# Loads by need, a prologue by channel halves, and attention's first tile beside the last pair's end

## What was changed

The loads are split by what needs them: the convolution taps and W1 first on the SyncE queue, x, identity and small columns on ScalarE's queue, the tables after the weights, and the feed-forward weights only after the first pair's C rows. In the prologue the sigmoid, softplus, delta and du are made for half 0 and half 1 apart, delta and du of half 0 on VectorE. TensorE gets matmuls whose results nothing reads (`warm`: 10, 8 and 6). In the first pair ScalarE's decays, turns and products and TensorE's products stand in another order. The first tile's q and k products, their rotation and squares stand ahead of the last pair's variance and norm, as do the 24 small products of the feed-forward biases, which were in the prologue. The order of the buffers in SBUF is changed so that the first tiles' inputs are free early. The diff, cut to its core:

```diff
-        first_list = [
-            (xin[:], x_pairs[0]), (ident[:], a["c_ident"]), (w1[:], a["L0_attn_W1"]), (b1[:], a["L0_attn_b1"]),
-            (cw[:], a["L0_attn_conv_w"].rearrange("(c p) k -> p c k", p=128)), (cb[:], a["L0_attn_conv_b"]),
-            (cwb, a["L0_attn_conv_w"].partition_broadcast(128)),
+        taps_list = [(cwb, a["L0_attn_conv_w"].partition_broadcast(128)), (w1[:], a["L0_attn_W1"])]
+        x_list = [(xin[:], x_pairs[0]), (ident[:], a["c_ident"])]
+        bias_list = [
+            (cw[:], a["L0_attn_conv_w"].rearrange("(c p) k -> p c k", p=128)), (b1[:], a["L0_attn_b1"]), (cb[:], a["L0_attn_conv_b"]),
         ]
-        FIRST_LOADED = 16 * len(first_list)
...
         @block.sync
         def _(sp):
-            for dst, src in first_list:
-                sp.dma_start(dst, src).then_inc(first_loaded, 16)
+            for dst, src in taps_list:
+                sp.dma_start(dst, src).then_inc(taps_loaded, 16)
             for dst, src in load_list:
                 sp.dma_start(dst, src).then_inc(weights, 16)
-            for dst, src in ffn_list:
-                sp.dma_start(dst, src).then_inc(ffn_loaded, 16)
+            for dst, src in table_list:
+                sp.dma_start(dst, src).then_inc(tables, 16)
 
             def x_load(n):
...
@@ -414,11 +434,13 @@
 
             x_load(1)
             c_spread(0)
+            for dst, src in ffn_list:
+                sp.dma_start(dst, src).then_inc(ffn_loaded, 16)
             for i in range(2, PAIRS):
                 x_load(i)
                 c_spread(i - 1)
             c_spread(PAIRS - 1)
-            sp.wait_ge(x_done, PAIRS)
+            sp.wait_ge(xt_ps, PAIRS)
 
             def two_blocks(l, t):
...
@@ -432,8 +454,11 @@
             def shifted_rows(l, t):
 
                 A, A0, n, j = ATT, counted(ATT_PER_LAYER, l), t // XB, t % XB
-                if l > 0 and j == 0:
-                    sp.wait_ge(FF["x_updated"], PAIRS * l - PAIRS + n + 1)
+                if j == 0:
+                    if l > 0:
+                        sp.wait_ge(FF["x_updated"], PAIRS * l - PAIRS + n + 1)
+                    else:
+                        sp.wait_ge(x_done, n + 1)
                 if t >= XB:
                     sp.wait_ge(A["v_made"], A0["v_made"] + t - XB + 1)
                 sp.dma_start(hT[:, j, :], xT[:, 2 * n + j // 2, 3 + 128 * (j % 2):131 + 128 * (j % 2)]).then_inc(h_loaded[j], 16)
@@ -442,7 +467,8 @@
                 for t in range(-7, TILES):
                     if t + 7 < TILES:
                         shifted_rows(l, t + 7)
-                    if t == -4 and l == 0:
+                    if t == -3 and l == 0:
+                        sp.wait_ge(x_done, PAIRS)
                         sp.dma_start(x0T[0:64], xT[0:64, :, 3:S + 3]).then_inc(x0_saved, 16)
                         sp.dma_start(x0T[64:128], xT[64:128, :, 4:S + 4]).then_inc(x0_saved, 16)
...
@@ -456,8 +482,13 @@
 
         @block.tensor
         def _(pe):
-            pe.wait_ge(first_loaded, FIRST_LOADED)
             pe.wait_ge(consts_p, 1)
+            def warm(count):
+                for k in range(count):
+                    nc.tensor.matmul(pB[:, 1, 1, 0:128], ones_mean[:], ones_mean[:], start=True, stop=True)
+
+            warm(10)
+            pe.wait_ge(x_first, X_FIRST)
 
...
@@ -570,8 +605,12 @@
                         b_rows(i, q + 1)
                     elif not last:
                         b_rows(i + 1, 0)
+                    if q == 1 and first:
+                        skip_rows(i, 0)
+                        skip_rows(i, 1)
                     if q == 1 and not last:
                         u_rows(i + 1, 0)
+                    if q == 1 + first and not last:
                         u_rows(i + 1, 1)
                     if q == 3 and not last:
                         u_rows(i + 1, 2)
...
@@ -612,26 +648,23 @@
 
 
             transposes(0)
-            pe.wait_ge(taps_ready, 1)
             for part in range(2 * NH):
+                if part < 2:
+                    pe.wait_ge(taps_ready, 2 * part + 2)
                 u_rows(0, part)
+            warm(8)
             pe.wait_ge(weights, LOADED)
-            pe.wait_ge(consts_v, 1)
+            pe.wait_ge(wx_ready, 1)
             xp_rows(0)
             dt_rows(0)
-            pe.wait_ge(ffn_loaded, FFN_LOADED)
-
-            for l in range(DEPTH):
-                for c in range(2 * NC):
-                    w = CW[c % NC]
-                    c0 = 128 * (c % NC) + HID * (c // NC)
-                    k = 2 * NC * l + c
-                    mm = nc.tensor.matmul(pY[0:w, 0, k:k + 1], F[l]["w1"][:, c0:c0 + w], F[l]["lb"][:], start=True, stop=True)
-            mm = nc.tensor.matmul(pY[:, 0, 2 * NC * DEPTH:2 * NC * DEPTH + 1], less_mean[:], bo[:], start=True, stop=True)
-            mm.then_inc(b1_ps, 1)
+            pe.wait_ge(columns, COLUMNS)
+            pe.wait_ge(wo_less, 1)
+            nc.tensor.matmul(pY[:, 0, 0:1], less_mean[:], bo[:], start=True, stop=True).then_inc(bo_ps, 1)
+            pe.wait_ge(first_exp, 1)
+            bT_rows(0)
+            warm(6)
             b_rows(0, 0)
             pe.wait_ge(sp_a, 1)
-            bT_rows(0)
             turn_du(0, 0)
             pe.wait_ge(bT_copied, 1)
             pairs(pe, step)
@@ -639,12 +672,6 @@
             sum_states(PAIRS - 1, NQ - 2)
             sum_states(PAIRS - 1, NQ - 1)
             pe.wait_ge(gate_e, PAIRS)
-            out_rows(PAIRS - 1)
-            variance_rows(PAIRS - 1)
-            pe.wait_ge(x_done, PAIRS)
...
@@ -777,10 +804,27 @@
                         mm = nc.tensor.matmul(pE[:], f["wo"][:, c, :], oT[:, c, :], start=(c == 0), stop=(c == HP - 1))
                     mm.then_inc(A["projected"], 1)
 
+                def state_space_end():
+
+                    pe.wait_ge(ffn_loaded, FFN_LOADED)
+                    pe.wait_ge(scan, NQ * PAIRS)
+                    qk_rows(0, 0)
+                    out_rows(PAIRS - 1)
+                    for l in range(DEPTH):
+                        for c in range(2 * NC):
+                            w = CW[c % NC]
+                            c0 = 128 * (c % NC) + HID * (c // NC)
+                            k = 2 * NC * l + c
+                            mm = nc.tensor.matmul(pY[0:w, 0, k:k + 1], F[l]["w1"][:, c0:c0 + w], F[l]["lb"][:], start=True, stop=True)
+                    mm.then_inc(b1_ps, 1)
+                    variance_rows(PAIRS - 1)
+                    pe.wait_ge(x_done, PAIRS)
+                    pe.wait_ge(tabs, 1)
+
                 def step(i):
...
@@ -869,9 +915,14 @@
 
         @block.scalar
         def _(act):
+            for dst, src in x_list:
+                act.dma_start(dst, src).then_inc(x_first, 16)
+            for dst, src in bias_list:
+                act.dma_start(dst, src).then_inc(biases, 16)
+            for dst, src in column_list:
+                act.dma_start(dst, src).then_inc(columns, 16)
...
@@ -983,14 +1034,20 @@
 
             def step(i, first, last):
                 for q in range(NQ):
-                    if q == 0:
+                    if q == 0 and not first:
                         duT_copy(i, 0)
                     if q == 1 and not last:
                         x_copy(i + 1)
+                    if q == 1 and first:
+                        decay(i, 2)
+                    if q == 1 and not first:
+                        decay(i, 4)
                     if q == 1:
-                        decay(i, 4)
                         duT_copy(i, 1)
                         products(i, 0)
+                    if q == 1 and first:
+                        decay(i, 3)
+                        decay(i, 4)
                     if q == 2 and not first:
                         skip_scaled(i, 0)
                     if q == 2:
...
@@ -1041,21 +1098,43 @@
                         decay(i + 1, 3)
 
             x_copy(0)
-            act.wait_ge(weights, LOADED)
+            act.wait_ge(columns, COLUMNS)
             nc.scalar.activation(nA[:], nA[:], ACT.Exp).then_inc(a_exp, 1)
-            u_sigmoid(0, True)
+            act.wait_ge(first_conv, 1)
+            nc.scalar.activation(usg[:, 0, :], pW[:, 0, :], ACT.Exp, scale=-1.0, bias=nub[:, 0:1]).then_inc(first_sig, 1)
+            act.wait_ge(first_sig, 1)
+            nc.scalar.activation(usg[:, 0, :], usg[:, 0, :], ACT.Ln, bias=one[:]).then_inc(first_sig, 1)
+            act.wait_ge(first_sig, 2)
...
+            act.wait_ge(first_dt, 1)
+            nc.scalar.activation(sp_m[:, 0, :], pW[:, 0, :], ACT.Relu, bias=bdt[:, 0:1])
+            nc.scalar.activation(sp_l[:, 0, :], pW[:, 0, :], ACT.Abs, bias=bdt[:, 0:1]).then_inc(first_exp, 1)
+            act.wait_ge(first_exp, 1)
+            nc.scalar.activation(sp_l[:, 0, :], sp_l[:, 0, :], ACT.Exp, scale=-1.0).then_inc(first_exp, 1)
+            act.wait_ge(first_exp, 2)
+            nc.scalar.activation(sp_l[:, 0, :], sp_l[:, 0, :], ACT.Ln, bias=one[:]).then_inc(first_sp, 1)
```

(160 more changed lines are left out.)

36 lines of the change are left out of this document (10 added, 26 removed).

## The program it belongs to

```python
gate = sigmoid(x @ W2 + b2)
u = sigmoid(causal_conv(x @ W1 + b1, conv_w, conv_b))          # 4 taps
xp = u @ x_proj_w                                              # 64 + 16 + 16 columns
delta = softplus(xp[..., :64] @ dt_proj_w + dt_proj_b)
h = exp(delta * A) * h + delta * B * u                         # scan over the rows, per channel and state
y = sum_n(h * C) + u * D_skip
x = layernorm(x + (y * gate) @ Wo + bo)
for l in range(2):                                             # shift: half of the channels one row back
    q, k, v = split(shift(x) @ wqkv[l])                        # q, k: unit length, scales, rotary
    x = x + local_attention(q, k, v) @ wo[l]
    h = layernorm(shift(x)) * lg[l] + lb[l]
    a, g = split(h @ w1[l] + b1[l])
    x = x + (a * gelu(g)) @ w2[l] + b2[l]
x = layernorm(x_after_first_block + x)
```

## Baseline

| what | value |
|---|---|
| time, median of 3 runs (range) | 1214.01 us (1213.08 to 1214.91) |
| profiled execution: its time, its span | 1212.8 us, 1211.0 us |
| granted TensorE clock, mean | 0.973 of full speed |
| busy: TensorE, VectorE, ScalarE, GpSimd | 91%, 79%, 74%, 74% of the span |
| u of the first pair ready (end of ScalarE L895) | 22.42 us |
| split of B of the first pair on GpSimd (L1527 to L1538) | 26.47 to 31.23 us |
| delta by softplus, then du of half 0 (ScalarE L910 to GpSimd L1553) | 30.20 to 37.56 us |
| last state-space product on TensorE (L550) ends | 462.06 us |
| norm of the last pair ends (VectorE L1251) | 471.11 us |

### Its profile

One profiled execution on the slowest core, in us unless ns is written; L12 is line 12 of the kernel. 1 busy time (PEld: TensorE's weight loads), 2 busy tenths in 40 slices (PEclk: granted clock), 3 DMA queues, 4 the chain that ended last, 5 costly groups with the idle time before them and its releaser, 6 DMA issues. The chain is left out here.

```text
span 1211.0 us, 23426 instructions
## 1 busy us (share of the span) xinstructions
PE 1104.9 (91%) x8014; PEld 617.1 (51%) x8014; DVE 955.0 (79%) x979; ACT 895.1 (74%) x2228; POOL 900.6 (74%) x762
## 2 busy tenths in 40 slices
PE   5899999999999885799999998998799999997995
PEld 2444545455454442456666665433466666665442
DVE  3799999999999993888888885244888888885255
ACT  2888898898989761588888888422588888888443
POOL 1699999999999973899888895001899888895601
PEclk8799999999999898999999999999999999999998
DMA  6321313223131203111001000000111001100002
GB/s 191 137 93 56 123 49 126 75 73 117 32 139 49 91 1 62 45 26 28 18 24 26 24 23 11 9 0 0 29 26 28 23 19 26 26 21 11 1 1 70
DMA packets 41727, 58.31 MB, mean 48 GB/s; under 512 B 7386, under 2 KB 28612, under 8 KB 41668
## 3 DMA queue, kind: packets, MB, share of 16 engines
q1 hardware_dynamic: 41668, 57.57, 15.9%
HBM read 40.51 MB, written 2.36 MB: 35 GB/s over the span
## 5 line engine op out<-in xcount | busy, mean ns | idle before, releaser
L1234 DVE TENSOR_TENSOR_SCAN hb<-dA,pB 128x1024 f32<-128x1024 f32 x128 | 290.6, 2282 | 14.4 <-PE pB L531 9.1
L1567 POOL TENSOR_TENSOR hb<-hb,csb 128x1024 f32<-128x1024 f32 x104 | 244.2, 2363 | 16.2 <-DVE hb L1234 16.1
L1600 POOL TENSOR_TENSOR qk<-t 128x1024 f32<-128x1024 f32 x64 | 151.2, 2362 | 110.2 <-DVE t L1353 110.2
L550 PE MATMUL pY<-hb,ident 128*128 128x512 f32 x464 | 222.0, 597 | 4.2 <-POOL hb L1565 4.1
L1112 ACT ACTIVATE P<-P,less 128x128 f32<-128x128 f32 x512 | 198.1, 392 | 1.4 <-DVE less L1374 1.4
L939 ACT ACTIVATE dA<-delta,nA 128x510 f32<-128x510 f32 x256 | 164.5, 708 | 25.7 <-DVE hb L1234 22.4
L1628 POOL TENSOR_TENSOR P<-P,rs 128x1024 f32<-128x1024 f32 x64 | 121.4, 1897 | 55.0 <-DVE rs L1389 54.8
L686 PE MATMUL pA<-wqkv,hT 128*128 128x512 f32 x256 | 128.6, 627 | 28.7 <-ACT qk_sq L1085 21.4
L550 PEld LDWEIGHTS pY<-hb,ident 128*128 128x128 f32 x464 | 84.6, 191 | 82.6 <-issue 69.8
L1623 POOL TENSOR_TENSOR qk<-qk,rn 128x1024 f32<-128x1024 f32 x64 | 121.8, 1903 | 5.0
L1225 DVE TENSOR_TENSOR pB<-du,pB 128x1024 f32<-128x1024 f32 x80 | 96.9, 1211 | 8.7 <-PE pB L534 4.3
(11 more groups left out here) (166 smaller groups left out, 2508.0 us busy)
## 6 DMA issues: line engine op xcount, KB each, us to landing
csb<-c_rows SPq DMA_DIRECT2D x64, 512.0 KB, 3.8
Vm<-V SPq DMA_DIRECT2D x64, 128.0 KB, 2.4
hT<-xT SPq DMA_DIRECT2D x64, 64.0 KB, 1.8
xin<-in_L_attn_x SPq DMA_DIRECT2D x8, 256.0 KB, 4.3
x0T<-xT SPq DMA_DIRECT2D x2, 1024.0 KB, 11.4
out<-rows SPq DMA_DIRECT2D x8, 256.0 KB, 3.6
wqkv<-in_L_ffn_wqkv SPq DMA_DIRECT2D x2, 768.0 KB
w1f<-in_L_ffn_w SPq DMA_DIRECT2D x2, 341.0 KB
```

The lines of the kernel that those rows point to most:

```text
L550: mm = nc.tensor.matmul(pY[:, q // NG, :], ident[:], hb[HB[q]][:, k, :], start=False, stop=(q % NG == NG - 1 and k == states - 1), skip_gr ...
L1234: nc.vector.tensor_tensor_scan(hb[HB[q]][:].rearrange("p k t -> p (k t)"), dA[q % NDA][:].rearrange("p k s t -> p (k s t)"), pB[:, q % 2]. ...
L1567: nc.gpsimd.tensor_tensor(state[:], state[:], csb[:, q % NG], ALU.mult).then_inc(hc_done, 1)
L1600: nc.gpsimd.tensor_tensor(qk[j][:], t1[j % 2][:], t2[j % 2][:], ALU.add).then_inc(A["qk_rotated"], 1)
```

## On the chip

Run time went down by 1.5%.

| kernel | median (range) of the runs | ratio to before, 95% interval |
|---|---|---|
| before | 1214.46 us (1213.08 to 1215.19) | |
| changed | 1195.06 us (1191.95 to 1198.92) | 0.9846 (0.9816 to 0.9875) |

The change saves 19.4 us. The profiled execution of the changed kernel took 1197.92 us, 1196.1 us of it span, and lies in the upper part of its range; in these runs the changed kernel spreads over 7 us, the kernel before over 2 us.

What follows compares the result with a forecast made beforehand. The prediction took prologue and passage into attention as bound by chains of dependent work, not engine load, with VectorE pacing the pairs between; 12.5 + 1.5 + 7 = 21 us won, so 1193 us, range 1187 to 1201.

Steps and rivals of the forecast that it cites:

- Tap products from 7.2 us: Prologue: with the convolution taps loaded first, TensorE's tap products start at about 7.2 us, instead of 9.90.
- Tap products nearer full speed after the warming matmuls: Prologue: after the warming matmuls the tap products run nearer full speed, with u ready near 16.5 us instead of 22.4.
- The next products in half the time: Prologue: the four TensorE products after the tap products, 3.78 us before, take half at 0.43 us each.
- Softplus to du in about 4 us instead of 7.4: Prologue: softplus, delta and du by halves, on VectorE instead of GpSimd, shorten from 7.4 us to about 4.
- The split of B as the last to arrive, near 24 us: Prologue: GpSimd's split of B (4.8 us) ends near 24 us and holds the first scan product to about 25.
- Prologue in sum: Prologue: VectorE's first product for the scans comes at about 25 us instead of 37.67, 12.5 us won.
- First pair, 1.5 us: First pair: VectorE's 3.48 us wait for the first turned set shrinks to about 1 us; some may return; 1.5 us won.
- Passage, 7 us: Passage into attention: norm some 2.5 us later, but second tile's products directly behind it, near 473.5 instead of 480.75; 7 us won.
- The way to the other side, late C rows and first tiles: Later feed-forward loads and the copy of x delay C rows and attention's first tiles: about 1218 us; chance of slower 0.02.

## Afterwards

### Why the prediction was right, and where its steps missed

The forecast was 1193 us, 1187 to 1201, from 12.5 us in the prologue, 1.5 us in the first pair and 7 us in the passage into attention. Measured were 1195.06 us against 1214.46. **Main cause: two chains of waiting work became shorter, and they stand one behind the other on the chain that ends last. The passage changed alone took 1205.01 us against 1214.41 (9.4 us); with only the first attention tile put back behind the norm the changed kernel took 1204.16 us against 1212.54 before (8.4 us for the rest, above all the prologue: its first product for the scans started at 28.52 us instead of 37.67).** The two ratios multiply to 0.9857, the whole change has 0.9846. Within the prologue the parts were not all told apart. That the engines' loads do not set these stretches was the right start: their busy times stayed (TensorE 1104.9 and 1106.0 us, VectorE 955.0 in both).

- **Tap products from 7.2 us (missed).** The step took the start of the tap products to move 2.7 us with the taps' load. The taps did land 2.4 us earlier, near 5.2 us, but the last load is another one now: W1, issued right behind them, took 5.8 us from issue to landing instead of 2.5 and landed near 7.0, and the identity took 6.0 instead of 2.4. So VectorE started 0.6 us earlier, and TensorE's products at 9.23, not 7.2. With the weights and tables behind them held back on SyncE's queue, W1 still took 5.4 us and VectorE started at 6.64, within the 6.50 to 7.01 us of the other profiles; whether the small columns on ScalarE's queue or the first loads' own bytes set this stays open. The Trainium skill, "DMA: Bandwidth & Descriptors", section "Issuing engines are not separate DMA queues", says that loads started by different engines run on the same DMA engines and interleave; the trace agrees, the identity and W1, issued from two queues at once, both took longer.
- **Tap products nearer full speed after the warming matmuls (in some executions).** In the profiled execution they stood 0.85 us apart until 15.06 and took 9.86 us in all, in a second profile of the same kernel 7.11 us. That is 2.75 us of difference with no edit, and with it u came at 21.44 in the first and at 18.19 in the second, not at 16.5. The Trainium skill, "TensorE: Matmul & The Clock Gate", section "Part 1: The HAM clock gate (the "warmup" mystery)", says that the number of slow matmuls at the start differs from run to run of one kernel; the two profiles agree.
- **The next products in half the time (right).** Four took 3.78 us before and 1.98 us after. But this does not need the matmuls put there: in the execution profiled without them these four and the four with x_proj_w before them took 1.98 and 1.96 us, after a wait of 2.49 us instead of 4.00. Nor do the matmuls secure it: with them in place and both halves made together the four with x_proj_w took 3.31 us once.
- **Softplus to du in about 4 us instead of 7.4 (right, a little short).** It took 4.75 us (25.43 to 30.18). Of the 4.75 us, 0.6 are a slow sum on VectorE (see the end). Putting both halves together again, sigmoid and softplus, moved the first scan product 4.5 us later, 1.35 us of it by slower products on TensorE.
- **The split of B as the last to arrive, near 24 us (missed).** It ended at 28.90, ahead of du (30.18). Both start from the same copy of u @ x_proj_w, and the way over the delta products and softplus to du took 6.0 us (24.21 to 30.18), the split 4.6 us (24.31 to 28.90), so du holds the first product. Both came later than forecast because u did. Prologue in sum: 7.4 us in the profiled execution, 10.6 us in the second, 12.5 forecast.
- **First pair, 1.5 us (missed).** The wait for the first turned set did fall from 3.48 to 1.51 us, and the forecast had seen that something would come back; it came at the next step, 1.58 us behind TensorE's tap products for the second pair, which now stand after the turned set. 0.3 us were left. With both halves made together this wait fell to 0.53 us and that for the first turned set was gone: part of what the halves win is lost again here.
- **Passage, 7 us (right mechanism, one term too large).** The norm was to come 2.5 us later and came 1.4 us later: the first tile's products (1.88 us) run in part while the last gated product is made, and the 24 small bias products (2.45 us) in part while ScalarE makes the squares that the variance needs; each costs about 0.7 us. What the second tile gained was seen right: it waited 9.6 us after the norm before, 0.06 us now. 8.2 us by the trace.
- **The way to the other side, late C rows and first tiles (did not come).** GpSimd's first product with the C rows started at 35.03 us instead of 41.30, right behind its own work, and the second tile waited for the norm, not for a load.

That the total came within about 2 us is thus in part luck. The prologue's shortfall of 5 us in that execution was made good in part by the passage, and in part by executions in which TensorE was at full speed earlier, which the forecast had not told apart. A sum of 7.4 + 0.3 + 8.2 us, and 0.6 us in the later pairs, less 1.5 us at a stretch of the lower clock near 740 us, makes 15.0 us, and the spans of the two profiled executions differ by 14.9 us. In the second profile 10.6 + 0.4 + 8.2 + 0.8 us less 1.5 us make 18.5 us, and its span is 18.4 us shorter than before.

### What to carry to other kernels

Where a kernel passes from one stage to the next, find the first work of the new stage that does not need the last result of the old one and put it in the engines' queues ahead of the wait: here one tile of 64 gave 8.2 us by the trace (9.4 us by the times of the passage alone), with the norm's delay of 1.4 us paid. In a prologue, splitting by halves shortens the chain to the first product, but see what the early start meets next: 4.5 us won at the first product were 1.9 us at the fifth step's scan. Read a stretch that depends on TensorE's first microseconds in more than one profile, and forecast when the last of the loads lands that a step needs: a load moved ahead can leave the wait to the one behind it, as the taps did to W1.

### What the runs showed of the hardware that was not expected

- The same sixteen tap products took from 7.11 to 9.86 us in five executions with 4.1 to 4.6 us of warming matmuls ahead of them. TensorE worked from 1.97 to 6.60 and from 7.28 to 8.40 in the profile with 9.86 us, and its tap products stood 0.85 us apart until 15.06, 0.43 later. The distance says the lower of the two levels, 1.2 GHz, though the profile's granted clock reads 1.00 from 9 to 15 us there; in the profile with 8.80 us (first attention tile behind the norm), with the same distance of 0.85 us until 12.44, it reads 0.50 from 9 to 12 us. Where the two disagree, this text goes by the distance.
- Profiled executions differ in where the granted clock falls to 0.50. Two short stretches of it, near 415 and 740 us, went with about 1.5 us each in the second profile of the changed kernel; in two profiled variants (both halves together, no warming matmuls) the granted clock was 1.00 there. Whether their edits or chance decided this is not shown.
- VectorE's sum of two 128x512 tiles (delta) took 1.30 us in the changed kernel, from 28.15, where GpSimd's last step of the split of B was running (27.75 to 28.90), and 0.69 us with both halves made together, from 29.97, where GpSimd had ended at 27.92. Timeline of VectorE and GpSimd in the changed kernel:

```profile
27.75 1.15 POOL L1640 TENSOR_TENSOR bc_s<-bc_r,bc_t 48x512 bf16<-48x512 f32 x1
...
28.15 1.30 DVE L1405 TENSOR_TENSOR delta<-sp_m,sp_l 128x512 f32<-128x512 f32 x1 [6.97 <-ACT sp_l L1123]
```

The Trainium skill, "SBUF — State Buffer", section "SBUF: two separate sides", says that a VectorE operation with two SBUF inputs and a GpSimd operation that reads SBUF exclude each other for the length of an instruction; the trace agrees: the sum ended at 29.45, 0.55 us after GpSimd, near the 0.69 us that it takes alone. The sum on VectorE thus took as long as the 1.26 us on GpSimd before; what it won is that it did not queue behind the split there, by an estimate from these rows 0.7 us (28.90 + 1.26 = 30.16 against 29.45).
